# Graph network on one core: the attention's per-node scores kept in SBUF and spread to the edges inside the pass, and the last convolution's node layer in another order

## The chip, the cores and the metric

The kernel runs on one core of one Trainium2 chip. A core has a matrix engine (PE), a vector engine (DVE), a scalar engine (ACT), a general engine (POOL), and a queue engine (SP) that issues DMAs. The metric is device time in microseconds (us) from the first to the last instruction of one execution, with what lies around it. A difference under about 0.2% is what a measurement of this kernel can't tell from none.

## The reference, cut to what matters

Four graph layers run one after the other on 12500 nodes with 128 features and 200000 edges that are sorted by their target node `dst`; behind each stands a layer norm over `x + layer(x)`. The change touches the seam between layer L2 (two graph convolutions) and layer L3 (attention over edges).

```python
q, k, v = x @ Wq, x @ Wk, x @ Wv                      # 4 heads of 32
scores = einsum('ehd,hd->eh', q[src], a_q) + einsum('ehd,hd->eh', k[dst], a_k)
scores = where(scores >= 0, scores, 0.2 * scores)
scores = scores + sum(q[src] * embed_table[edge_type], -1)
ex     = exp(scores - segment_max(scores, dst)[dst])
out    = segment_sum(ex / segment_sum(ex, dst)[dst] * v[src], dst) @ Wout + bout
```

For each edge the score needs four numbers of its target node, `k[dst]` times `a_k`, one for each head. They are called kd here. How kd comes from the nodes to the edges is what is changed. The kind of an edge (0, 1 or 2) picks one of three products with the embedding.

## The kernel before

All stages run in order, with a barrier between blocks: setup, node table "L0 messages", a pass by source, node layer L0, message pass, L1, edge pass E2, node table L2a, edge pass E3, node layer L2b, attention setup, attention pass, attention border, node layer L3. Within a stage every engine has its own program, written out by hand, and semaphores tie them. There is no scheduler.

Nodes lie in 98 columns of 128. A node stage works on 14 windows of 7 columns (`WB = 7`, `NWIN = 14`). Edges lie in 1568 tiles of 128 (`TE = 128`, `NT = 1568`). The attention pass works on halves of 16 tiles (`HB = 16`), 98 halves in all. In a tile, edges with the same target form a run; `ranks` holds for each edge the number of its run in the tile, and runs have places in one long list over all tiles (`tile_place` is a tile's first place, `place` a node's).

**Node layer L2b.** POOL gathers the sums of E3 for each node (L1069, 98 gathers). For window k DVE adds them up (`update`, L1204 to L1208), ACT applies relu (L1163), DVE takes mean and variance (`norm`, L1246 to L1251), ACT takes the root (L1168), DVE makes scale and shift (L1257, L1258), ACT writes the normed rows `nx` in seven instructions (L1172), PE turns them (L1118), ACT copies the turned rows (L1177), PE multiplies by Wv and by the score weights (L1125, L1127: fourteen products in f32), and DVE copies the results out of PSUM (L1272 to L1274), which the code calls `table`. In DVE's program `table(k - 1)` stands between variance and scale of window k. The kd columns go to `kd_node` (L1273), and behind its gathers POOL scatters `kd_node` to `kd_edge` in DRAM, 98 scatters that write 16 bytes for each node at the place of its first edge (L1076).

**Attention setup.** It loads `kd_edge`, the starts of runs, the edge kinds and, through 13 more gathers (L2143), the kd of each row's first run. DVE fills each run with its first value by scans (L2175), PE turns the result (L2194, L2195), and DVE writes `kd_T` and three masks of the kinds `kind_T` (L2179, L2182), 13 times.

**Attention pass.** In each half POOL issues 16 gathers of source rows (L2240) into a ring of three buffers. DVE picks the kind's product with the masks (L2267), adds `kd_T` (L2273), PE turns the scores (L2311), DVE scans for the maximum in each run (L2282 to L2286), ACT takes the exponent (L2337), PE turns it back (L2317, L2318), DVE weights the gathered rows (L2292) and hands POOL its next indices (L2298), and PE sums runs with one-hot matrices (L2327: 16 products of f32, each in two parts), which ACT moves out of PSUM and SP stores. DVE builds the one-hot matrices of the next half (L2260) right behind.

At the start the stage "L0 messages" also fills `kd_edge` with zeros by one DMA from ACT's queue (L923), and the setup works out `spot`, the scatter's index.

## Time and profile before

| | |
|---|---|
| median of 3 runs | 12285.85 us (12284.65 to 12287.38) |
| the profiled execution, its own time | 12286.41 us |
| its span, first to last instruction | 12284.7 us |
| mean granted clock of PE | 0.722 of full speed |
| POOL busy | 8401.7 us, 68% |
| PE, PE weight loads, DVE, ACT busy | 52%, 40%, 40%, 25% |
| L2b's first gather, attention setup's first DMA | at 9643.55, at 9913.11 us |
| attention pass, first gather to last | 10025.45 to 11984.41 us |

A busy share is a mean over stages with different limits, so the table says only that no engine is full over the whole. What bounds a stage is read from its own stretch. Durations below are of the one profiled execution. A granted clock of 0.5 is 1.2 GHz, 1.0 is 2.4 GHz.

### The profile page before, as it was taken

Reading aid. Unit: us, or ns where it says so; the run is one execution under the profiler, and the core shown is the slowest. Engines: PE = TensorE matmul, PEld = TensorE weight load, DVE = VectorE, ACT = ScalarE, POOL = GpSimd, SP = SyncE. Lnnn points to the kernel's source line nnn. Section 1 sums busy time; section 2 is a strip of 40 time slices with the busy share of each in tenths; the row PEclk is TensorE's granted clock in tenths of the full one; section 3 lists DMA queues with packets and bytes.
Section 4 is the critical chain, followed back from the end, with each engine's and each line's share of the span. In section 5 each row is a group of like instructions: output and inputs, shape, how many; then the busy total and the mean of one; then the engine's idle time right before and its main releaser. Section 6 shows DMA issues by size and latency. Waiting matters only on the chain. (4 is left out here: it accounts for less than half of the span.)

```text
span 12284.7 us, 146053 instructions
## 1 busy us (share of the span) xinstructions
PE 6449.0 (52%) x33894; PEld 4921.5 (40%) x33894; DVE 4907.7 (40%) x13977; ACT 3019.1 (25%) x5509; POOL 8401.7 (68%) x9102
## 2 busy tenths in 40 slices
PE   1366666678699999953333333333333423333333
PEld 1244444478455555543333333333333313333332
DVE  6355555554465655641111112111111424343344
ACT  4122222211554544531111110111111202222123
POOL 3677777744177777757777776777777647777773
PEclk6688888899899999975555556555555556666665
DMA  5733333367344444443333334333333533433433
GB/s 188 170 104 104 104 104 104 104 217 232 98 132 136 131 132 135 131 122 106 104 107 104 104 107 112 104 106 105 104 107 104 138 63 115 119 115 115 119 115 82
DMA packets 1153415, 1474.85 MB, mean 120 GB/s; under 512 B 408364, under 2 KB 893906, under 8 KB 1103137
## 3 DMA queue, kind: packets, MB, share of 16 engines
q1 hardware_dynamic: 871696, 894.29, 23.2%
q0 software_dynamic: 274944, 575.97, 17.3%
q10 hardware_dynamic: 6672, 3.41, 0.1%
q8 instruction: 42, 0.69, 0.0%
q14 instruction: 61, 0.49, 0.0%
HBM read 818.37 MB, written 654.59 MB: 120 GB/s over the span
## 5 line engine op out<-in xcount | busy, mean ns | idle before, releaser
L1350 POOL DMA_INDIRECT E_got<-table,E_idx x3136 | 2958.3, 943 | 1023.4 <-issue 955.1
L1385 PE MATMUL ps<-E_got,E_onehot 128*128 128x128 f32 x6272 | 1463.2, 427 | 2479.4 <-DMA E_got<-table,E_idx 2454.6
L1385 PEld LDWEIGHTS ps<-E_got,E_onehot 128*128 128x128 f32 x6272 | 1358.1, 329 | 2584.5 <-issue 2584.5
L1901 POOL DMA_INDIRECT m_got<-table,idx x1568 | 1483.2, 946 | 711.4 <-issue 475.7
L1617 POOL DMA_INDIRECT by_source<-to_send,pos_i x1568 | 1528.2, 975 | 489.3 <-issue 457.2
L2240 POOL DMA_INDIRECT a_got<-table,a_idx x1568 | 1482.3, 945 | 534.1 <-issue 477.6
L1361 DVE COPY E_idx<-src_T 128x8 int32 (+1 forms) x392 | 92.9, 237 | 3182.3 <-PE ps L1385 3181.5
L1407 ACT ACTIVATE E_sums<-ps 128x512 f32<-128x512 f32 x784 | 468.0, 597 | 3482.6 <-PE ps L1385 3482.6
L2327 PE MATMUL ps<-a_msg,a_onehot 128*128 128x136 f32 x3136 | 646.3, 385 | 353.5 <-DVE a_msg L2292 299.9
L2327 PEld LDWEIGHTS ps<-a_msg,a_onehot 128*128 128x128 f32 x3136 | 593.9, 281 | 401.9 <-issue 323.7
L1553 PE MATMUL ps<-of_bucket,up_to 128*128 128x400 bf16 x392 | 163.2, 416 | 777.7 <-DVE of_bucket L1505 692.7
L2013 DVE TENSOR_TENSOR m_got<-m_got,ps 128x512 f32<-128x512 f32 x392 | 269.7, 688 | 726.4 <-DMA m_got<-table,idx 571.1
L1556 PE MATMUL ps<-carry,pick_last 128*128 128x400 f32 x784 | 535.2, 777 | 0.0
L1728 PE MATMUL ps<-g_rows,g_onehot 128*128 128x130 f32 x3968 | 471.6, 278 | 92.8 <-ACT g_part L1691 62.5
L1728 PEld LDWEIGHTS ps<-g_rows,g_onehot 128*128 128x128 f32 x3968 | 453.2, 192 | 111.2 <-issue 111.0
L1913 PE MATMUL ps<-m_got,m_onehot 128*128 128x128 f32 x3136 | 455.8, 289 | 79.0 <-ACT m_got L1971 69.0
L1365 DVE TENSOR_TENSOR E_onehot<-ps,E_rank 128x1016 f32<-128x1016 f32 x392 | 476.9, 1217 | 14.3
L2346 ACT ACTIVATE a_sums<-ps 128x272 f32<-128x272 f32 x784 | 311.3, 397 | 688.4 <-PE ps L2327 673.4
L1521 DVE TENSOR_TENSOR s_picked<-ps,of_bucket 128x400 f32<-128x400 f32 x392 | 225.3, 575 | 635.0 <-ACT carry L1588 417.3
L1913 PEld LDWEIGHTS ps<-m_got,m_onehot 128*128 128x128 f32 x3136 | 381.7, 192 | 180.4 <-issue 178.2
L1572 PE MATMUL ps<-rows_in,turned_hot 128*128 128x128 f32 x3136 | 396.5, 280 | 107.4 <-ACT turned_hot L1592 105.6
L1553 PEld LDWEIGHTS ps<-of_bucket,up_to 128*128 128x128 bf16 x392 | 38.9, 99 | 1032.5 <-issue 1032.5
(431 smaller groups left out, 12577.7 us busy)
## 6 DMA issues: line engine op xcount, KB each, us to landing
runs<-E_sums SPq DMA_DIRECT2D x196, 1024.0 KB
g_rows<-by_source SPq DMA_DIRECT2D x124, 1056.0 KB
runs<-a_sums SPq DMA_DIRECT2D x98, 1088.0 KB
rows_in<-by_run SPq DMA_DIRECT2D x1568, 64.0 KB
runs<-m_sums SPq DMA_DIRECT2D x98, 1024.0 KB
E_got<-table,E_idx POOLq DMA_INDIRECT x3136
ea<-edge_attr SPq DMA_DIRECT2D x97, 512.0 KB
by_source<-valid SPq DMA_DIRECT2D x1, 27456.0 KB
```

The source lines that it names most:

```text
L1350: nc.gpsimd.indirect_dma_start(got[:, v, t, :], None, tab_in, bass.IndirectOffsetOnAxis(ap=idx4[:, v, t:t + 1], axis=0)).then_inc(gathered ...
L1365: nc.vector.tensor_tensor(onehot[:, v, :, 0:TE - 1], numbers[:, 0:TE - 1].unsqueeze(1).to_broadcast([TE, UT, TE - 1]), rank4[:, v, :].unsq ...
L1385: ins = nc.tensor.matmul(bank(2 * (v % 2) + t // 4)[:, (t % 4) * F:(t % 4 + 1) * F], onehot[:, v, t, :], got[:, v, t, :], start=True, stop ...
L1407: nc.scalar.activation(sums[:, s, first:first + 4, :].rearrange("p t f -> p (t f)"), bank(2 * (v % 2) + q), ACT.Copy).then_inc(evacuated[0 ...
L1556: nc.tensor.matmul(cum(q), pick_last[:, :], carry[:, :].unsqueeze(1).to_broadcast([TE, 4, BUCKETS]), start=False, stop=True).then_inc(cum_ ...
L1572: ins = nc.tensor.matmul(bank(4 + q)[:, t * F:(t + 1) * F], turned_hot[:, q, t, :], rows_in[:, v, 4 * q + t, :], start=True, stop=True)
L1617: nc.gpsimd.indirect_dma_start(by_source, bass.IndirectOffsetOnAxis(ap=pos_i[:, v, t:t + 1], axis=0), to_send[:, v, t, :], None).then_inc( ...
L1728: ins = nc.tensor.matmul(out_of(v % 2, g), onehot[:, v, g, k, :], rows_in[:, v, g, k * AW:k * AW + SUM_W], start=k == 0, stop=k == GTS - 1)
L1901: nc.gpsimd.indirect_dma_start(got[:, v, t, :], None, tab_in, bass.IndirectOffsetOnAxis(ap=idx4[:, v, t:t + 1], axis=0)).then_inc(gathered ...
L1913: ins = nc.tensor.matmul(bank(5 + r % 2)[:, t * F:(t + 1) * F], onehot[:, r, t, :], got[:, r // 2, (r % 2) * GT + t, :], start=True, stop= ...
L2240: nc.gpsimd.indirect_dma_start(got[:, g, t, :], None, table3, bass.IndirectOffsetOnAxis(ap=idx3[:, g, t:t + 1], axis=0)).then_inc(gathered ...
L2327: ins = nc.tensor.matmul(bank(4 + q % 4)[:, (t % 2) * RW:(t % 2 + 1) * RW], onehot[:, s, t, :], msg[:, s, t, :], start=True, stop=True)
```

## The change

Nothing of kd goes through DRAM any more. Five edits belong together.

1. In L2b the kd of a window is split into three bf16 parts whose sum is the f32 value (`kd_parts`). A one-hot matrix in bf16 says which run of its column's list each node is (`of_place`, a comparison of `in_run` with the numbers 0 to 127, which lie in PSUM). PE multiplies the two, so that kd stands in the order of places (`by_place`), and ACT copies it, 128 places for each of the seven columns, to a computed address of a long SBUF row (`kd_place`, 12 partitions). The address comes from `first_place`, eight numbers that ACT loads into registers for each window. The copies of one window follow each other by a wait, since each overwrites the padding of the one before.
2. The order of L2b's engines changes: relu of window k + 1 stands before `nx` of window k, `table(k - 1)` on DVE stands behind scale and shift of window k, the copy of the Wv product moves from DVE to ACT (`keep_values`). Sums are formed in place, and `x` is loaded in a ring of four windows.
3. The scatter, the zero fill, `spot` and the attention setup are gone.
4. In the attention pass, PE loads 16 places into registers in each half, reads 128 columns of `kd_place` at each (`run_kd`, 16 small matmuls that also turn them), ACT copies the result (`kd_run`), and PE multiplies it by 16 one-hot matrices `run_hot` (`edge_kd`, 16 small matmuls). DVE makes `run_hot` from the ranks, which SP loads from DRAM, spread to all 128 partitions (1 MB for each half), and sums the three parts (`kd`). The work for half n + 1 stands in half n, between the turned exponents and the large products.
5. The edge kinds are loaded, turned and kept as bf16 numbers in L2a; the setup stores the ranks to DRAM.

```diff
@@ setup
+            sp.dma_start(ranks_d.rearrange("(c p) k -> p c k", p=128), ranks[:, :, :]).then_inc(setup_dma.sem, 16)
@@ node_table, L0 messages, ACT
-                    act.dma_start(kd_edge[0:NCH * TE * TE, :].rearrange("(p a e) h -> p a (e h)", p=128, a=rest),
-                                  zeros[:, 0:TE].unsqueeze(1).to_broadcast([128, rest, TE])).then_inc(window_in[0].sem, 16)
@@ node_table, L2a, PE behind the last product
+                    for k in range(NCH):
+                        ins = nc.tensor.transpose(bank(k // 4)[:, (k % 4) * TE:(k % 4 + 1) * TE], type_f[:, k, :], ident[:, :])
@@ node_layer, L2b, PE
+                def by_place(k):
+                    pe.wait_ge(kd_ready.sem, kd_ready.at(k + 1))
+                    if k:
+                        pe.wait_ge(kd_kept.sem, kd_kept.at(WB * k))
+                    for j in range(WB):
+                        ins = nc.tensor.matmul(ps[0:3 * H, j * TE:(j + 1) * TE], kd_parts[:, k % 2, j, :, :].rearrange(
+                            "p k h -> p (k h)"), of_place[:, k % 2, j, :], start=True, stop=True)
+                    ins.then_inc(kd_placed.sem, 1)
                     if has_table:
                         table(k)
+                    if kind == "L2b" and k:
+                        by_place(k - 1)
@@ node_layer, L2b, ACT
+                def keep_places(k):
+                    _, at = nc.values_load_multi_w_load_instructions(first_place[0:1, k, :], engines=(mybir.EngineType.Activation,),
+                                                                     min_val=0, max_val=N)
+                    act.wait_ge(kd_placed.sem, kd_placed.at(k + 1))
+                    for j in range(WB):
+                        nc.scalar.activation(kd_place[:, bass.ds(at[j], TE)], ps[0:3 * H, j * TE:(j + 1) * TE], ACT.Copy
+                                             ).then_inc(kd_kept.sem, 1)
+                        act.wait_ge(kd_kept.sem, kd_kept.at(WB * k + j + 1))
@@ node_layer, L2b, DVE in norm(k)
+                    if kind == "L2b":
+                        if k >= 2:
+                            dve.wait_ge(kd_placed.sem, kd_placed.at(k - 1))
+                        nc.vector.tensor_tensor(of_place[:, k % 2, :, :], numbers.unsqueeze(1).to_broadcast([NP, WB, TE]),
+                                                in_run[:, columns(k)].unsqueeze(2).to_broadcast([NP, WB, TE]), ALU.is_equal)
@@ node_layer, L2b, POOL
-                        for w in range(NW):
-                            nc.gpsimd.indirect_dma_start(kd_edge, bass.IndirectOffsetOnAxis(ap=spot[:, w:w + 1], axis=0),
-                                                         kd_node[:, w, :], None).then_inc(gathered[2].sem, 16)
@@ attention_pass, PE, called for n + 1 behind the turned exponents of half n
+                def kd_of_edges(n):
+                    _, places = nc.values_load_multi_w_load_instructions(
+                        tile_place[0:1, bass.ds(n * HB, HB)], engines=(mybir.EngineType.PE,), min_val=0, max_val=N)
+                    for t, at in enumerate(places):
+                        ins = nc.tensor.matmul(run_kd[:, t * 3 * H:(t + 1) * 3 * H], kd_place[:, bass.ds(at, TE)], pick_part[:, :],
+                                               start=True, stop=True)
+                    ins.then_inc(run_kd_ready.sem, 1)
+                    pe.wait_ge(hot_ready.sem, hot_ready.at(n + 1))
+                    pe.wait_ge(run_kd_out.sem, run_kd_out.at(n + 1))
+                    for t in range(HB):
+                        ins = nc.tensor.matmul(edge_kd[:, t * 3 * H:(t + 1) * 3 * H], run_hot[:, t, :],
+                                               kd_run[:, t * 3 * H:(t + 1) * 3 * H], start=True, stop=True)
```

The next rows are ACT's program in one window of L2b before, with what each row waits for.

```order
L1163 ACTIVATE L2b_res<-L2b_res 128x896 [waits product_out]
L1168 ACTIVATE L2b_std<-L2b_mv,eps_ln 128x7 [waits variance]
L1172 ACTIVATE L2b_nx<-L2b_res,L2b_drift,L2b_std 128x128 [waits stored1,scaled]
L1172 ACTIVATE L2b_nx<-L2b_res,L2b_drift,L2b_std 128x128 x6
L1177 ACTIVATE L2b_turned<-ps 128x896 [waits normed_turned]
```

And now, in a window from 2 on. `L1232` is the copy of the Wv product, `L1212` loads the eight numbers, and each `L1216` pair is a wait (`hid_ready` counts the copies) with a copy; seven stand where two are shown.

```order
L1244 ACTIVATE L2b_std<-L2b_mv,eps_ln 128x7 [waits variance]
L1226 ACTIVATE L2b_agg<-L2b_agg 128x896 [waits product_out]
L1250 ACTIVATE L2b_nx<-L2b_agg,L2b_drift,L2b_std 128x128 [waits stored1,scaled]
L1250 ACTIVATE L2b_nx<-L2b_agg,L2b_drift,L2b_std 128x128 x6
L1232 ACTIVATE L2b_tab<-ps 128x7x128 [waits tab_stored0,table_product]
L1212 TENSOR_LOAD first_place
L1212 ISA x16
L1216 ISA [waits ea_out]
L1216 ACTIVATE kd_place<-ps 12x128
...
L1259 ACTIVATE L2b_turned<-ps 128x896 [waits normed_turned,hid_ready]
```

Behind `nx` and ahead of the turned rows' copy there now stand the product's copy, the register load with its 16 register instructions, and seven copies that wait for each other.

DVE's program from a window's sums of squares on, before, where `L1272` to `L1274` are `table` of the window before:

```order
L1251 BN_AGGR L2b_mv<-L2b_stats 128x2 [waits norm_chain]
L1251 BN_AGGR L2b_mv<-L2b_stats 128x2 x6
L1272 COPY L2b_tab<-ps 128x7x128 [waits tab_stored0,table_product]
L1273 COPY kd_node<-ps 128x28
L1274 COPY L2b_tab<-ps 128x7x16
L1257 RECIPROCAL L2b_std<-L2b_std 128x7 [waits deviation,variance]
L1258 SCALAR_TENSOR_TENSOR L2b_drift<-L2b_mv,L2b_std 128x7 [waits norm_chain]
L1204 TENSOR_TENSOR L2b_res<-L2b_agg,L2b_own 128x896 [waits rows_gathered5,window_in1,nodes_in5,normed]
L1206 TENSOR_TENSOR L2b_res<-L2b_res,dinv 128x896 [waits update_chain]
```

And now, with the comparison `L1344`, whose wait `ea_out` counts `by_place` of the windows before, and the six instructions of the splitting (`L1367` to `L1372`):

```order
L1337 BN_AGGR L2b_mv<-L2b_stats 128x2 x6
L1344 TENSOR_TENSOR of_place<-ps,in_run 128x896 [waits ea_out]
L1348 RECIPROCAL L2b_std<-L2b_std 128x7 [waits deviation,variance]
L1349 SCALAR_TENSOR_TENSOR L2b_drift<-L2b_mv,L2b_std 128x7 [waits norm_chain]
L1367 COPY kd_rest<-ps 128x28 [waits tab_stored0,table_product]
L1368 CAST kd_parts<-kd_rest 128x7x4 [waits dve_chain]
L1369 TENSOR_TENSOR kd_rest<-kd_rest,kd_parts 128x28 [waits dve_chain]
L1370 CAST kd_parts<-kd_rest 128x7x4 [waits dve_chain]
L1371 TENSOR_TENSOR kd_rest<-kd_rest,kd_parts 128x28 [waits dve_chain]
L1372 CAST kd_parts<-kd_rest 128x7x4 [waits dve_chain]
L1373 COPY L2b_tab<-ps 128x7x16
```

The table's part moved behind scale and shift, and the comparison with its wait on PE came in ahead of them.

PE's program in one half of the attention pass, before:

```order
L2311 MATMUL ps<-ident,score 64x128 [waits ea_out]
L2313 REGISTER_ALU
L2314 REGISTER_ALU [waits msg_out]
L2315 REGISTER_ALU [waits hid_out]
L2317 MATMUL ps<-ident,ex 128x64 [waits ef_ready]
L2318 MATMUL ps<-ident,top_start 128x64
L2320 ISA
L2325 ISA [waits msg_out,onehot_ready0]
L2327 MATMUL ps<-a_msg,a_onehot 128x136 [waits evacuated0]
L2327 MATMUL ps<-a_msg,a_onehot 128x136 x7
```

And now, where `agg_scaled` counts `run_hot` and `x_turned_out` counts ACT's copy; PE turns the exponents right ahead of the first row, and at the dots stand 15 more pairs like the last one above them.

```order
L2334 ISA
L2334 TENSOR_LOAD tile_place
L2334 ISA x32
L2337 ISA
L2337 MATMUL ps<-pick_part,kd_place 128x12
...
L2341 REGISTER_ALU [waits agg_scaled]
L2344 MATMUL ps<-kd_run,run_hot 128x12 [waits x_turned_out]
L2344 MATMUL ps<-kd_run,run_hot 128x12 x15
L2365 ISA
L2370 ISA [waits msg_out,onehot_ready0]
L2372 MATMUL ps<-a_msg,a_onehot 128x136 [waits evacuated0]
```

Between the turned exponents and the large products there came a load of 16 numbers, 32 register instructions, and 32 small matmuls.

## Rows read from the trace of the kernel before

**Rows 1.** Busy time of each engine in 500 us of the attention pass.

```profile
core 0: us, PE busy (x) PEld busy (x) DVE busy (x) ACT busy (x) POOL busy (x), PEclk, DMA share, GB/s
10500.00:11000.00 500.00, 185.12 (x883) 161.34 (x884) 199.30 (x400) 102.44 (x255) 378.09 (x401) 0.66 0.39 116
```

**Rows 2.** Gathers of the pass: ns min/median/max, first and last start, idle ahead.

```profile
L2240 POOL DMA_INDIRECT a_got<-table,a_idx x1568: 940/944/1065, 10025.5 to 11984.4; - x196
  issue: 477.6, 1567
```

**Rows 3.** One half: start us, us busy, engine, line, tiles, [idle ahead <-releaser].

```profile
11007.31 0.59 DVE L2267 TENSOR_TENSOR picked<-a_got,kind_T 128x64 f32<-128x64 f32 x3 [9.29 <-DMA a_got<-table,a_idx]
11009.14 0.39 PE L2311 MATMUL ps<-ident,score 128*64 128x128 f32 x1 [8.00 <-DVE score L2276]
11012.37 2.29 DVE L2292 TENSOR_TENSOR a_msg<-a_got,ps 128x2048 f32<-128x2048 f32 x1 [1.32 <-ACT a_msg L2339]
11014.91 3.99 PE L2327 MATMUL ps<-a_msg,a_onehot 128*128 128x136 f32 x16 [3.12 <-DVE a_msg L2292]
11019.38 2.12 PE L2327 MATMUL ps<-a_msg,a_onehot 128*128 128x136 f32 x16 [0.49 <-ACT a_sums L2346]
11027.59 0.59 DVE L2267 TENSOR_TENSOR picked<-a_got,kind_T 128x64 f32<-128x64 f32 x3 [9.71 <-DMA a_got<-table,a_idx]
```

**Rows 4.** A register instruction of PE's sequencer in that half.

```profile
L2320 PEldq FUSED_REGOPS  x1: 42/42/42, 11011.4 to 11011.4; - x1
```

**Rows 5.** SP's register loads: one of eight values, five of twenty.

```profile
L1483 SPq FUSED_REGOPS  x8: 147/147/159, 488.5 to 490.3; - x8
L1483 SPq TENSOR_LOAD <-tile_place x1: 527/527/527, 488.0 to 488.0; - x1
L846 SPq TENSOR_LOAD <-last_rows_i x5: 1541/1731/1872, 322.3 to 450.3; - x5
```

**Rows 6.** Fourteen bf16 matmuls of the setup.

```profile
142.96 1.16 PE L684 MATMUL ps<-is_unit,is_ten 128*80 128x80 bf16 x14 [19.13 <-DVE is_unit L615]
```

**Rows 7.** Node layer L2b: window 1's table copy, then a later cycle.

```profile
9700.21 1.09 DVE L1272 COPY L2b_tab<-ps 128x896 f32<-128x896 f32 x1 [2.20 <-PE ps L1127]
9835.47 1.09 DVE L1272 COPY L2b_tab<-ps 128x896 f32<-128x896 f32 x1 [2.19 <-PE ps L1127]
9837.18 2.80 ACT L1172 ACTIVATE L2b_nx<-L2b_res,L2b_drift,L2b_std 128x128 f32<-128x128 f32 x7 [3.56 <-DVE L2b_drift L1258]
9841.83 0.92 ACT L1177 ACTIVATE L2b_turned<-ps 128x896 f32<-128x896 f32 x1 [1.84 <-PE ps L1118]
9842.80 0.80 PE L1125 MATMUL ps<-w_Wv,L2b_turned 128*128 128x128 f32 x2 [1.00 <-ACT L2b_turned L1177]
```

**Rows 8.** L2b's last scatter, the setup's last instruction, the pass's first gather.

```profile
9901.39 0.96 POOL L1076 DMA_INDIRECT kd_edge<-kd_node,spot  x1 [0.30 <-issue]
10023.45 0.38 DVE L2182 TENSOR_SCALAR kind_T<-ps 128x32 f32<-128x32 f32 x3
10025.45 0.94 POOL L2240 DMA_INDIRECT a_got<-table,a_idx  x1 [56.53 <-DVE a_idx L2250]
```

**Rows 9.** L0 messages: the zero fill, SP's loads and first store.

```profile
kd_edge<-zeros ACTq DMA_DIRECT2D x1, 3328.0 KB, 22.2
291.98 27.30 SPq L742 DMA_DIRECT2D L0m_in<-x  x13
329.19 6.30 SPq L850 DMA_DIRECT2D by_source<-zeros  x7
```

**Rows 10.** Setup: the store of marks, the next block's first instruction.

```profile
51.41 1.23 SPq L378 DMA_DIRECT2D starts_d<-marks  x1
62.10 1.39 POOL L406 MEMSET ranks<- 1x1568 f32 x1 [37.87 <-POOLq L331]
```

**Rows 11.** The last table of L2a, the first instruction of E3.

```profile
7638.11 1.09 DVE L973 TENSOR_TENSOR L2a_tab<-ps,dinv 128x896 f32<-128x896 f32 x1 [0.47 <-PE ps L897]
7642.83 0.29 DVE L1339 COPY ps<-iota_run 128x128 f32<-128x128 f32 x1 [3.62 <-PEq L835]
```

More of the change, by code:

```diff
@@ L1025, in res_of, with _ @@
         def res_of(k):
[L1026 removed]
+            return agg[:, columns(k), 0:F] if in_place else res[:, k % RING, :, :]
         with nc.Block() as block:
+            if kind == "L2b":
+                @block.gpsimd
+                def _(pool):
+                    nc.gpsimd.iota(of_partition[:, :], pattern=[[0, 1]], base=0, channel_multiplier=1,
+                                   allow_small_or_imprecise_dtypes=True)
             @block.vector
             def _(dve):
+                if kind == "L2b":
+                    nc.vector.tensor_copy(pick_part[:, :], ident[0:3 * H, 0:3 * H])
+                    nc.vector.tensor_copy(numbers, iota_run[:, :])
                 if not whole(x_in, NWIN - 1):
@@ L1042, in _ @@
                     sp.wait_ge(c["dve_setup"].sem, c["dve_setup"].at(1))
-                for k in range(NWIN):
-                    load_nodes(sp, xb[:, columns(k), :], x_in, k, nodes_in[k].sem)
+                for k in range(XR):
+                    load_nodes(sp, x_of(k), x_in, k, nodes_in[k].sem)
                     if k < 2 and has_own:
@@ L1136, in _ @@
                         table(k)
+                    if kind == "L2b" and k:
+                        by_place(k - 1)
+                if kind == "L2b":
+                    by_place(NWIN - 1)
             @block.scalar
@@ L1174, in _ @@
                     ins.then_inc(c["normed"].sem, 1)
+                    if kind == "L2b" and k:
+                        keep_values(k - 1)
+                        if k > 1:
+                            keep_places(k - 2)
                     if has_table:
@@ L1183, in update @@
                     ch = Chain(dve, update_chain, per_update, k)
-                    now, xk = res_of(k), xb[:, columns(k), :]
-                    if k >= RING:
+                    now, xk = res_of(k), x_of(k)
+                    if k >= RING and kind != "L2b":
                         dve.wait_ge(c["normed"].sem, c["normed"].at(k - RING + 1))
@@ L1245, in norm @@
                             dve.wait_ge(nodes_in[k].sem, nodes_in[k].at(16 * moves(x_in, k)))
-                        ch.link(nc.vector.tensor_tensor(now, now, xb[:, columns(k), :], ALU.add))
+                        ch.link(nc.vector.tensor_tensor(now, now, x_of(k), ALU.add))
                     for j in range(WB):
@@ L1260, in norm @@
                     assert ch.n == per_norm, (kind, ch.n)
+                    if k and kind == "L2b":
+                        table(k - 1)
                 def table(k):
@@ L2354, in load, with load_ranks @@
                         sp.dma_start(mark[h * HB:(h + 1) * HB, s, :], starts_d[halves(i, s), :]).then_inc(loaded[s].sem, 16)
-                load(0, 0)
-                load(0, 1)
+                def load_ranks(i, s):
+                    sp.dma_start(ranks_in[:, s, :], ranks_d[halves(i, s), :].rearrange("t e -> (t e)").partition_broadcast(TE)
+                                 ).then_inc(ranks_loaded[s].sem, 16)
+                for s in range(2):
+                    load_ranks(0, s)
+                    load(0, s)
                 with sp.Fori(0, NPASS - 1) as i:
```

282 lines of the change are left out of this document (147 added, 135 removed).

## Prediction

> **What bounds the kernel now.** I read the busy time by stretches first, since the change puts new work into two stages and takes one away. In the attention pass POOL is busy 378.09 us of 500, DVE 199.30, PE 185.12, at a mean clock of 0.66; the DMA engines are at 0.39 [rows 1]. 378 of 500 looks like slack, but the view of POOL's gathers says otherwise: a gather takes 944 ns, all of POOL's idle time ahead of them is "issue", and it never waits for another engine [rows 2]. So the pass is 1568 gathers in a row, 1958.9 us, 1.249 us each: 20.0 us for a half of 16 tiles, 98 halves. The timeline of one half shows the rest: DVE waits 9.29 and 9.71 us for the gathers [rows 3]. Nothing that stays inside those gaps costs anything.
>
> L2b is the other place. It is a closed chain: window 1's table copy starts at 9700.21, window 11's at 9835.47, so a window takes 13.53 us. In it, from the end of the products: DVE's copies of 1.3 us and scale and shift of 0.42 (`nx` starts 1.71 behind the copy), `nx` 2.80 in seven, PE's turning 1.85, the turned copy 0.92, and the products, 13.53 less 7.33 = 6.2 [rows 7]. Behind it POOL's scatters run to 9901.39 and the attention setup to 10023.45; the first gather goes at 10025.45 [rows 8].
>
> **The pass, part by part.** Call the start of the picks t = 0. DVE gets `run_hot`, 2048 columns like `a_msg`'s 2.29 us, and the sum of parts, some 0.4, near a pick's size. It stands in idle time, of which 1.32 us lie ahead of `a_msg`, so `a_msg` ends near 8.7 instead of 7.35, and DVE is done over 6 us ahead of the next gathers' landing [rows 3]. Cost nothing; without that cover 98 × 2.7 = 265 us.
>
> PE is the question, because 32 small matmuls and a register load stand ahead of the large products in a program that runs in order. The exponents are turned at t = 4.5 (4.04 now, and the sum of parts ahead). Then:
> - The load of 16 numbers. SP's load of eight takes 0.527 us and of twenty 1.731 [rows 5]; between them I take 1.1 (0.9 to 1.5).
> - Register instructions: SP needs 1.8 us from the first to the eighth value, 0.257 each, so 16 take 4.1 [rows 5]. PE's own such instruction took 42 ns where SP's took 147 [rows 4, 5]. With 0.15 for a value it would be 2.4; I keep SP's, since it is the only row of a whole load.
> - 16 matmuls at a register's address: a register instruction of 0.042 [rows 4], one more like it, and 0.083 for the matmul and its weights (1.16 us for 14 bf16 ones of 80 columns [rows 6]): 0.17 each, 2.7.
> - ACT's copy and two handovers, 0.5.
> - 16 matmuls at fixed addresses, 0.1 each (0.083 and wider weights): 1.6 (1.3 to 2.1).
>
> Sum 10.0, so with the handover the large products start near t = 15.0 instead of 7.6. They take 3.99 and 2.12 with a gap of 0.48, 6.6 in all [rows 3]: the two groups have equal work, so the first ran near 1.2 GHz and the second near 2.4. The end is t = 21.6. The next half's scores reach PE at 20.0 + 1.83 + 0.4, with a little handover 22.4. Slack 0.8 us. If PE needs 17.3 to 20.9 us for what I give 19.2, that is −1.1 to +2.8. I take the middle: the pass keeps 20.0 us for a half. In the last half nothing hides the 15.0 − 7.6 = 7.4 us by which the large products start later; I take +6, since they may find the clock higher by then.
>
> The ranks add 1 MB for each half to the transfers. 0.39 of the engines moves 116 GB/s [rows 1], so 1 MB is about 3.5 us of all engines, starting near t = 6 and over long before the last gather of the half is issued near 18.5. Cost 0; the share would go to about 0.55.
>
> Here a rule bears on the case. The Trainium skill, "Runtime: NRT & Kernel Launch", section "Instruction fetch mechanics", says that a TENSOR_LOAD costs about 200 ns for each register even in bulk. By it 16 registers would be 3.2 us and PE 2.1 us longer, which would speak against this change. The trace disagrees: eight took 0.527, 66 ns each, and twenty 87 ns each [rows 5]. None of these rows is PE's own, though.
>
> **L2b, part by part.** Copies of seven pieces go from DVE to ACT and wait for each other, and DVE's comparison waits for `by_place` of two windows back. That one stands in PE's program behind the products of window k − 1, so a new ring closes: products(k − 1), `by_place` 1.0 (seven bf16 matmuls at 0.083 [rows 6] and handovers), comparison 1.1 (896 columns like the copy's 1.09 [rows 7]), scale and shift 0.45, `nx` 2.80, and on ACT the Wv copy 0.95, the register load, the seven kept copies, the turned copy 0.95, then the products 6.2. The register load is 0.53 + 8 × 0.257 = 2.6 [rows 5], of which the Wv copy covers 0.9: 1.7. A kept copy is 0.40, as one of `nx`'s seven, and its wait 0.13 (DVE to PE took 0.25 from the end of `a_msg` to the large products, ACT to PE 0.05 from the turned rows to the products [rows 3, 7]): 3.7. PE's turning is hidden behind these. Sum 18.85, with one more handover 19.0 (17.3 to 20.5) against 13.53. What is queued behind ACT's self-waits is the turned copy, and PE's products wait for it.
>
> From 9700.2, twelve windows: 9700.2 + 12 × 19.0 = 9928.2 for the last products. Behind them the Wv copy 0.95, registers 1.7, window 12's kept copies 3.7, `by_place` 1.0, registers partly covered 1.5, copies 3.7: 12.6, so 9940.8. The scatters' tail and the whole setup are gone. The pass's first gather came 1.6 us behind the setup's last instruction [rows 8]; with 1.4 now, 9942.2. Against 10025.45 that is −83.2 us: the longer ring loses 66, while the time from the last products to the first gather falls from some 163 to 14.
>
> **The small edits.** In "L0 messages" the 3.3 MB fill, which lands in 22.2 us, ran beside the loads; SP issues these to 319.28 and its first store comes at 329.19, 9.9 later [rows 9]. Half to all of that gap can be the fill's: −8.5 (−5 to −10.5). The store of ranks (0.85 MB, 2.9 us at the rate above, its issue like the 1.23 of `marks`) delays the block that starts at 62.10 [rows 10]: +3.5 (0 to 5). The setup loses three links of a chain: −0.4. The kinds' thirteen transposes and four copies in L2a stand in the 3.63 us between the last table's end and E3's first instruction, and behind the last product [rows 11]: +1. Constants ahead of L2b's block: +0.7.
>
> **Sum.** 3.5 − 0.4 − 8.5 + 1 + 0.7 − 83.2 + 0 + 6 = −80.9. The profiled execution's own time is 12286.41, 0.56 above the median: 12286.4 − 80.9 = 12205.5, and 12205 against the median.
>
> **The rivals.**
> 1. *PE binds the pass a little.* The slack of 0.8 us is smaller than its error. For: clock at 0.66, registers at SP's pace. With 0.5 us too much, 98 × 0.5 = +49: 12254 (12230 to 12290). Against: PE's own register instruction is faster. Chance 0.16.
> 2. *The other side: PE's sequence of scores, register load, small and large products outgrows POOL's half by over 0.85 us.* From there 98 × 0.85 = 83 eats the whole gain. If the small matmuls leave the clock low throughout, the large products take 2 × 3.99 + 0.5 = 8.5 instead of 6.6, a half becomes 21.1 us, and the sum +108: 12313. If the load took the 2.1 us more that a dearer price for each register gives, a half is 21.3 and the sum +127: 12331; the rule cited above would do this. For: PE idles under the load, and the large products that start behind idle time took 3.99 [rows 3]. Against: those also started behind 3.12 us of idle time, and the second group still came to 2.12. Chance 0.12, 0.05 of it for the load.
> 3. *The change doesn't do to L2b what I say:* the waits in the new ring are hidden, a window stays at 13.5 to 15 us, and −56 to −77 come on top: 12128 to 12149. For: each part has a double buffer. Against: the comparison names `by_place` of the window before last, and PE's order puts it behind products. Chance 0.07.
> 4. *The ring in L2b is longer*, above 20.5: each further us is 12. At 22 it is 12241. Chance 0.03.
>
> **How the numbers follow.** The forecast has 0.62, own range 12178 to 12230: L2b ±15 to 20, the fill and store ±4, the tail ±4. A measurement of this kernel tells no difference below 0.2%, 24.6 us, so "same" is 12261 to 12310. Faster: 0.62, 0.10 of rivals 3 and 4, 0.11 of rival 1, together 0.83; same: 0.05 of rival 1 and 0.02 of rival 2, 0.07; slower: the rest of rival 2, 0.10. The range 12165 to 12268 leaves out rival 2, most of 3 and the upper end of 1, some 0.2.
>
> **What would show it.** The steps hold if the first gather of the pass starts near 9942, L2b's windows are 19 us apart with the comparison waiting for PE and the turned copy behind the kept copies, and the gathers of the pass still wait for nothing but issue, 20.0 us for a half, with the large products some 15 us behind the picks. The first store of "L0 messages" should come near 321 and the block of 62.10 near 65.6. The prediction is wrong if POOL waits in the pass for indices or buffers (rivals 1 and 2; then I look at the clock and at the time from the turned exponents to the first large product), or if the windows of L2b are near 14 or above 21 us apart.

## The result, and the profile after

The changed kernel takes 12145.1 us in the median of four runs (12142.64 to 12149.2), the kernel before 12285.25 (four runs now); the ratio is 0.9887 with a 95% interval of 0.9872 to 0.9902. That is 140 us less. Forecast was 12205, a gain of 80.9, with a range down to 12165: right in direction, short by 60 us, and below the range.

The span of the profiled execution is 12140.9 us against 12284.7. From the first starts of the same instructions in both traces, it divides like this:

| stretch | before | after | change | forecast |
|---|---|---|---|---|
| start to the first load of "L0 messages" | 291.98 | 292.42 | +0.4 | +3.1 |
| to the first scatter of the pass by source (510.5, now 503.6) | 218.5 | 211.2 | −7.3 | −8.5 |
| to L2b's first load (9642.9, now 9634.2) | 9132.4 | 9130.6 | −1.8 | +1.7 |
| to the first gather of the attention pass (10025.5, now 9883.3) | 382.6 | 249.1 | −133.5 | −83.2 |
| to its last gather (11984.4, now 11839.4) | 1958.9 | 1956.1 | −2.8 | 0 |
| to the end | 300.3 | 301.5 | +1.2 | +6 |

The changed kernel has 9127.6 to 9132.4 in the third row in three traces, so its −1.8 is no more than traces differ. Fifty of the missing 63 us lie in one row, L2b with what follows it. The pass comes first all the same, since the greatest danger was seen there. The gathers of the pass (as in [rows 2]; durations in ns, minimum, median, maximum, then first and last start):

```profile
L2253 POOL DMA_INDIRECT a_got<-table,a_idx x1568: 940/944/1004, 9883.3 to 11839.4; - x196
...
  issue: 477.6, 1567
```

They still wait for nothing but issue. The busy time by engine in the same 500 us of the pass, which answers to [rows 1]:

```profile
core 0: us, PE busy (x) PEld busy (x) DVE busy (x) ACT busy (x) POOL busy (x), PEclk, DMA share, GB/s
10500.00:11000.00 500.00, 233.06 (x1680) 204.82 (x1680) 262.00 (x450) 112.22 (x282) 378.09 (x401) 0.66 0.53 169
```

PE has gone from 185.12 to 233.06 us, DVE from 199.30 to 262.00, the DMA engines from 0.39 to 0.53, and POOL stands at 378.09 to the hundredth. One half in the timeline, as in [rows 3] (start, us busy, engine, line, operation, tiles, idle ahead and what ended it):

```profile
10504.00 0.61 DVE L2290 SCALAR_TENSOR_TENSOR picked<-kind_T,a_got 128x64 f32<-128x64 f32 x3 [7.51 <-DMA a_got<-table,a_idx]
...
10506.24 0.27 PE L2355 MATMUL ps<-ident,score 128*64 128x128 f32 x1 [2.48 <-DVE score L2301]
...
10508.47 0.31 PE L2362 MATMUL ps<-ident,top_start 64*128 64x64 f32 x1
...
10510.59 2.28 DVE L2318 TENSOR_TENSOR a_msg<-a_got,ps 128x2048 f32<-128x2048 f32 x1
...
10514.34 1.98 PE L2337 MATMUL ps<-pick_part,kd_place 12*128 12x12 bf16 x16 [5.56 <-issue]
...
10516.91 0.57 PE L2344 MATMUL ps<-kd_run,run_hot 128*128 128x12 bf16 x16 [0.60 <-ACT kd_run L2382]
...
10517.34 3.92 PE L2372 MATMUL ps<-a_msg,a_onehot 128*128 128x136 f32 x16
...
10521.75 2.12 PE L2372 MATMUL ps<-a_msg,a_onehot 128*128 128x136 f32 x16 [0.49 <-ACT a_sums L2399]
...
10523.92 0.61 DVE L2290 SCALAR_TENSOR_TENSOR picked<-kind_T,a_got 128x64 f32<-128x64 f32 x3 [7.82 <-DMA a_got<-table,a_idx]
...
10526.15 0.27 PE L2355 MATMUL ps<-ident,score 128*64 128x128 f32 x1 [2.28 <-DVE score L2301]
```

The large products L2372 start 13.3 us behind the picks and end at 10523.87, 2.3 us before the next scores want PE at 10526.15 (the idle time in brackets there says 2.28). And PE's sequencer in this half, the load of 16 numbers with its register instructions, which answers to [rows 4, 5]:

```profile
L2334 PEldq FUSED_REGOPS  x17: 60/146/151, 10508.4 to 10514.0; - x17
...
L2334 PEldq TENSOR_LOAD <-tile_place x1: 1106/1106/1106, 10508.5 to 10508.5; - x1
```

The load took 1.106 us. The register instructions of the 16 values ("REGOPS") stand behind it for 4.4 us from the start of the first to the end of the last, 0.28 each, and the first small matmul starts 0.2 us after them.

Now L2b, one window from `by_place` to `by_place` (PE, ACT and DVE; it answers to [rows 7]):

```profile
9808.63 0.63 PEld L1175 LDWEIGHTS ps<-of_place,kd_parts 128*12 128x12 bf16 x7
...
9809.58 1.09 DVE L1344 TENSOR_TENSOR of_place<-ps,in_run 128x896 bf16<-128x896 f32 x1 [5.16 <-PE ps L1175]
...
9811.01 2.80 ACT L1250 ACTIVATE L2b_nx<-L2b_agg,L2b_drift,L2b_std 128x128 f32<-128x128 f32 x7 [5.42 <-DVE L2b_drift L1349]
...
9813.72 0.90 ACT L1232 ACTIVATE L2b_tab<-ps 128x896 f32<-128x896 f32 x1
...
9814.52 2.54 ACT L1216 ACTIVATE kd_place<-ps 12x128 f32 x7
...
9817.08 0.92 ACT L1259 ACTIVATE L2b_turned<-ps 128x896 f32<-128x896 f32 x1
...
9818.06 0.79 PE L1165 MATMUL ps<-w_Wv,L2b_turned 128*128 128x128 f32 x2 [2.43 <-ACT L2b_turned L1259]
...
9825.09 1.09 DVE L1344 TENSOR_TENSOR of_place<-ps,in_run 128x896 bf16<-128x896 f32 x1 [5.15 <-PE ps L1175]
```

From comparison (9809.58) to comparison (9825.09) are 15.51 us, and each row starts where the one above it ends: this is the ring that was forecast, but it was to be 19.0 us long. What isn't in it is ACT's register load:

```profile
L1212 ACTq FUSED_REGOPS  x8: 147/147/152, 9811.7 to 9813.3; - x8
...
L1212 ACTq TENSOR_LOAD <-first_place x1: 544/544/544, 9811.1 to 9811.1; - x1
```

It runs from 9811.1 to 9813.4 (the last register instruction starts at 9813.3), while the engine beside its sequencer is busy with `nx` (9811.01 to 9813.81). The last two windows' copies and the first gather:

```profile
9871.08 0.92 ACT L1232 ACTIVATE L2b_tab<-ps 128x896 f32<-128x896 f32 x1 [6.25 <-PE ps L1167]
...
9873.56 1.41 ACT L1216 ACTIVATE kd_place<-ps 12x128 f32 x4 [1.56 <-issue]
...
9878.88 2.55 ACT L1216 ACTIVATE kd_place<-ps 12x128 f32 x7 [2.50 <-issue]
...
9883.27 0.94 POOL L2253 DMA_INDIRECT a_got<-table,a_idx  x1 [111.15 <-DVE a_idx L2271]
```

Behind the last products the load does show, as 1.56 and 2.50 us ahead of the copies, for there ACT has nothing else to do.

### The profile page after: what moved, and what is told of

Its sections match the earlier page's. It is cut to its first block and busy times, and to the rows that moved or that the text cites. A ratio compares the mean times of both kernels' runs of the same rounds, so it can differ in the third digit from the quotient of the medians.

```text
span 12140.9 us, 158951 instructions
## 1 busy us (share of the span) xinstructions
PE 6627.7 (55%) x37108; PEld 5081.8 (42%) x37109; DVE 5137.7 (42%) x14142; ACT 3102.2 (26%) x5721; POOL 8294.3 (68%) x8992
## 5 line engine op out<-in xcount | busy, mean ns | idle before, releaser
L2372 PE MATMUL ps<-a_msg,a_onehot 128*128 128x136 f32 x3136 | 609.4, 369 | 47.7 <-ACT a_sums L2399 47.7
L2372 PEld LDWEIGHTS ps<-a_msg,a_onehot 128*128 128x128 f32 x3136 | 563.6, 268 | 75.9 <-ACT a_sums L2399 75.9
L2337 PE MATMUL ps<-pick_part,kd_place 12*128 12x12 bf16 x1584 | 194.8, 185 | 570.5 <-issue 570.4
```

Of the source, the lines that this page charges most:

```text
L2372: ins = nc.tensor.matmul(bank(4 + q % 4)[:, (t % 2) * RW:(t % 2 + 1) * RW], onehot[:, s, t, :], msg[:, s, t, :], start=True, stop=True)
```

## The experiments

All are edits of the changed kernel, except changed_again and changed_third, which are that kernel itself. Times are medians, with that of the kernel before on the same chip, since chips differ by up to 20 us.

| run | time | kernel before there | ratio, 95% interval |
|---|---|---|---|
| compare_behind | 12107.97 | 12279.93 | 0.9861, 0.9844 to 0.9877 |
| three_buffers | 12109.55 | 12279.93 | 0.9861, 0.9845 to 0.9877 |
| loads_twice_act | 12169.44 | 12279.93 | 0.9912, 0.9895 to 0.9928 |
| fixed_addresses | 12131.49 | 12279.93 | 0.9881, 0.9864 to 0.9897 |
| fill_back | 12164.41 | 12299.3 | 0.9891, 0.9874 to 0.9907 |
| eight_more_pe | 12371.2 | 12299.3 | 1.0062, 1.0045 to 1.0078 |
| sixteen_more_pe | 12627.34 | 12299.3 | 1.0269, 1.0251 to 1.0286 |
| behind_and_three | 12119.79 | 12299.3 | 0.9855, 0.9839 to 0.9872 |
| eight_more_late_store | 12297.42 | 12297.47 | 1.0001, 0.9992 to 1.0011 |
| sixteen_more_late_store | 12547.09 | 12297.47 | 1.0200, 1.0183 to 1.0218 |
| changed_again | 12159.92 | 12297.47 | 0.9889, 0.9873 to 0.9906 |
| three_again | 12118.86 | 12297.47 | 0.9854, 0.9838 to 0.9871 |
| eight_windows_ahead | 12149.51 | 12279.78 | 0.9894, 0.9877 to 0.9910 |
| changed_third | 12142.92 | 12279.78 | 0.9887, 0.9871 to 0.9904 |

### What closes L2b's ring

```diff
@@ compare_behind: node_layer, DVE, norm(k)
-                    if kind == "L2b":
-                        if k >= 2:
-                            dve.wait_ge(kd_placed.sem, kd_placed.at(k - 1))
-                        nc.vector.tensor_tensor(of_place[:, k % 2, :, :], ... )
                     ... reciprocal, drift ...
+                    (the same four lines)
                     if k and kind == "L2b":
                         table(k - 1)
```

> Edit of the changed kernel: in L2b the comparison that makes of_place, with its wait for by_place, moves behind scale and shift in DVE's program. Theory A (the ring of 15.51 us runs through this wait: products, by_place, comparison, scale, nx, Wv copy, kept copies, turned copy): nx of window k may then run beside the products of k - 1. ACT's ring alone is 10.7 us; the loop over two windows through DVE (comparison 1.1, splitting 1.5, update 4.5, sum and statistics 3.2, scale 0.7, nx 2.8, ACT 4.3, products 6.1, by_place 1.0, over two) gives 12.7, so windows 12.7 us apart, 12 x 2.8 = 34 us less than the changed kernel, near 12111. Theory B (ACT's seven copies, each with its wait, and the register load set the pace whatever DVE waits for): windows stay at 15.5, no change.

L2b's stretch, first load to the pass's first gather, fell from 249.1 to 214.3 us. In the timeline of this run:

```profile
9748.04 2.78 ACT L1250 ACTIVATE L2b_nx<-L2b_agg,L2b_drift,L2b_std 128x128 f32<-128x128 f32 x7
...
9749.88 1.09 DVE L1350 TENSOR_TENSOR of_place<-ps,in_run 128x896 bf16<-128x896 f32 x1 [2.08 <-PE ps L1175]
```

`nx` starts 1.8 us ahead of the comparison that it used to follow, and only the comparison waits for `by_place`. Windows are 12.99 and 12.23 us apart in turn, 12.6 in the mean against 12.7 expected.

```diff
@@ three_buffers: node_layer, L2b
-            of_place = sb("of_place", [NP, 2, WB, TE], BF16, at=buf)
+            of_place = sb("of_place", [NP, 3, WB, TE], BF16, at=buf)
-                        if k >= 2:
-                            dve.wait_ge(kd_placed.sem, kd_placed.at(k - 1))
+                        if k >= 3:
+                            dve.wait_ge(kd_placed.sem, kd_placed.at(k - 2))
```

(and `k % 3` where `of_place` is written and read)

> Edit of the changed kernel: of_place has three buffers in place of two, so the comparison waits for by_place of the window before; it stays ahead of scale and shift. Theory A: the wait is over before the comparison comes, and the loop through DVE gives 12.2 us a window, 12 x 3.3 = 40 us less, near 12105. Theory B: no change, 15.5. If this and the moved comparison come out alike, it is the wait that counts and not the 1.1 us of the comparison.

> The changed kernel with three buffers of of_place, once more, to compare it with the changed kernel on one chip. Theory A: 35 to 38 us faster than the changed kernel (first load of L2b to the pass's first gather 211 against 249 us). Rival: the difference of the first runs was the chip's, and it is under 10 us here.

> The changed kernel as it is, on the same chip as the next one. Its ratio to the kernel before should be 0.9887 again; the windows of L2b 15.5 us apart, loads of numbers in the pass 1.1 us.

Twice the same outcome. On one chip the three buffers took 12118.86 and the changed kernel 12159.92, 41 us more; of that 38.5 lie in L2b's stretch (249.8 against 211.3). In the run three_again:

```profile
9744.67 0.55 PEld L1167 LDWEIGHTS ps<-score_w,L2b_turned 128*128 128x128 f32 x2
...
9746.07 2.80 ACT L1250 ACTIVATE L2b_nx<-L2b_agg,L2b_drift,L2b_std 128x128 f32<-128x128 f32 x7
...
9756.90 1.06 DVE L1344 TENSOR_TENSOR of_place<-ps,in_run 128x896 bf16<-128x896 f32 x1
...
9758.30 2.80 ACT L1250 ACTIVATE L2b_nx<-L2b_agg,L2b_drift,L2b_std 128x128 f32<-128x128 f32 x7
```

The comparison stands ahead of `nx` as in the changed kernel, but has no idle time in brackets any more, and a window takes 12.23 us. So it is the wait that cost, not the 1.1 us of the comparison.

> Edit of the changed kernel: of_place with three buffers, and the comparison behind scale and shift. Theory A: the loop through DVE no longer holds the comparison ahead of nx nor its wait: 11.2 to 12.2 us a window, 40 to 52 us less than the changed kernel, 12093 to 12105. Theory B: 15.5, no change.

Both edits together give 211.1 us for the stretch, no more than the three buffers alone. What then sets the 12.2 us was worked out ahead as the loop through DVE over two windows; the length agrees, but no run took that loop apart.

### What the registers and the copies cost

```diff
@@ loads_twice_act: node_layer, ACT, keep_places(k), ahead of the wait for by_place
+                    _, more = nc.values_load_multi_w_load_instructions(first_place[0:1, k, :], ... )
@@ fixed_addresses: the same function
-                    _, at = nc.values_load_multi_w_load_instructions(first_place[0:1, k, :], ... )
-                        nc.scalar.activation(kd_place[:, bass.ds(at[j], TE)], ...
+                        nc.scalar.activation(kd_place[:, (k * WB + j) * TE:(k * WB + j + 1) * TE], ...
```

> Edit of the changed kernel: ACT loads the eight numbers of a window twice ahead of the kept copies. In the changed kernel the load starts with nx (9811.1, nx at 9811.01) and its last register instruction is at 9813.3, while the copies start at 9814.5. Theory A (ACT's sequencer loads while nx runs, and 1.1 us of cover is left): the second load takes 2.4 us, of which 1.3 show in each window: 12 x 1.3 = 16 us, and some 5 us behind the last products, +21, near 12166. Theory B (the prediction's picture, the load stands in the ring at its full length less the Wv copy): 2.6 us each, 14 x 2.6 = +36, near 12181.

> Edit of the changed kernel: the kept copies go to fixed addresses, column by column, and ACT loads no numbers in L2b; kd then stands in other places of the row than the pass reads, so the scores are other ones. Theory A (loads hidden under nx): windows stay 15.5 us apart, and only the two gaps behind the last products, 1.6 and 2.4 us, go: -3 to -4, near 12141. Theory B (loads in the ring): 1.7 us a window, -20 and more, 12120 or less.

With two loads ACT's timeline reads:

```profile
9822.61 2.80 ACT L1252 ACTIVATE L2b_nx<-L2b_agg,L2b_drift,L2b_std 128x128 f32<-128x128 f32 x7 [6.86 <-DVE L2b_drift L1351]
...
9825.32 0.90 ACT L1234 ACTIVATE L2b_tab<-ps 128x896 f32<-128x896 f32 x1
...
9827.54 2.55 ACT L1218 ACTIVATE kd_place<-ps 12x128 f32 x7 [1.33 <-issue]
```

Now 1.33 us of idle time stand ahead of the copies, and windows are 16.96 us apart: the second load shows 1.45 us of its 2.4, near the 1.3 that the cover of 1.1 left over. At its full length a load would have shown 2.4.

Without any load:

```profile
9803.24 1.09 DVE L1342 TENSOR_TENSOR of_place<-ps,in_run 128x896 bf16<-128x896 f32 x1 [4.65 <-PE ps L1175]
...
9808.17 2.04 ACT L1214 ACTIVATE kd_place<-ps 12x128 bf16<-12x128 f32 x7
...
9818.25 1.09 DVE L1342 TENSOR_TENSOR of_place<-ps,in_run 128x896 bf16<-128x896 f32 x1 [4.65 <-PE ps L1175]
```

Windows are 15.01 us apart, 0.5 less. None of it is the load: the seven copies now take 2.04 us where they took 2.54. The wait of each for the last one is still there, so an address from a register costs 0.07 us a copy: each copy is as long as before (0.27), but in the changed kernel a register instruction of 0.04 stands ahead of it, and the next copy starts 0.38 us behind the one before, not 0.30. I had expected nothing there; L2b's stretch came out 10.4 us shorter, 12 × 0.5 and the two gaps at the end.

### What the pass has to spare

```diff
@@ eight_more_pe (sixteen_more_pe: HB in place of HB // 2): attention_pass, PE, kd_of_edges(n)
                     _, places = nc.values_load_multi_w_load_instructions( ... )
+                    _, more = nc.values_load_multi_w_load_instructions(
+                        tile_place[0:1, bass.ds(n * HB, HB // 2)], engines=(mybir.EngineType.PE,), min_val=0, max_val=N)
```

> Edit of the changed kernel: in the pass PE loads eight numbers more in each half, ahead of its small matmuls. The cost is 0.53 + 8 x 0.277 = 2.75 us. Theory A (PE is free for 2.3 us ahead of the next scores, 10523.87 to 10526.15): it outgrows POOL's half by 0.5 us, 98 x 0.5 = +45, near 12190; the gathers then show a wait. Theory B (other room, since the buffers decouple PE from POOL or the clock rises with less idle time): no change.

> Edit of the changed kernel: the same with a second load of all sixteen numbers, 1.11 + 16 x 0.277 = 5.5 us in each half. Theory A: 5.5 less 2.3 = 3.2 us a half, 98 x 3.2 = +315, near 12460. Theory B (PE isn't what binds, or only a part of the load shows): under +100.

Both were far off: 2.15 and 4.8 us a half (12160 for the changed kernel on this chip, 0.9887 times the kernel before) where 0.5 and 3.2 were expected. The loads of numbers of the first of them, over the whole pass, sixteen (L2334) and eight (L2336):

```profile
L2334 PEldq TENSOR_LOAD <-tile_place x99: 1117/2645/3404, 9895.5 to 12072.7; - x99
L2336 PEldq TENSOR_LOAD <-tile_place x99: 587/591/604, 9901.6 to 12079.7; - x99
```

The added load costs its 0.59, but the old one, which stands ahead of it, went from 1.1 to 2.6 us. In the timeline (SP, PE, POOL):

```profile
10518.00 0.37 SPq L2426 DMA_DIRECT2D runs<-a_sums  x1
...
10519.45 0.22 PE L2364 MATMUL ps<-ident,top_start 64*128 64x64 f32 x1
...
10525.20 0.94 POOL L2253 DMA_INDIRECT a_got<-table,a_idx  x1 [3.06 <-DVE a_idx L2324]
...
10529.83 0.32 PE L2339 MATMUL ps<-pick_part,kd_place 12*128 12x12 bf16 x2 [10.15 <-issue]
```

SP issues the store of a half's sums, 1.09 MB, at 10518.00, and the load of sixteen starts at 10519.5, 1.5 us later. Two of the 99 loads had no store ahead and took 1.12 and 1.29; the other 97 began 1.4 to 1.8 us behind a store and took 2.3 to 2.8, one of them, right behind a transfer of ranks as well, 3.40. In the changed kernel the same load mostly stands further behind the store:

```profile
L2334 PEldq TENSOR_LOAD <-tile_place x99: 1102/1109/2224, 9882.1 to 11849.2; - x99
```

Its length follows the distance. The 71 loads that began 3.5 us or more behind a store took 1.10 to 1.16, those 3.0 to 3.5 us behind up to 1.39, two at 2.76 us 1.62, and one at 2.0 us (10728.1) 2.22. One load at 11826.5 took 2.19; it began 3.0 us behind a store and 2.4 behind a transfer of ranks. So the store was moved away:

```diff
@@ eight_more_late_store, sixteen_more_late_store: attention_pass, SP, half n
                 wait z_ready(n + 1); load marks; wait hot_ready(n + 1)
+                store the sums of half n - 1
                 load_ranks
-                store the sums of half n
```

> Edit of the run with eight numbers more: SP stores a half's sums (1.09 MB) one half later, behind the wait for the next run_hot, so that it doesn't run while PE loads its numbers. There the load of sixteen took 2.6 us wherever a store had been issued 1.4 to 1.8 us before it, and 1.1 where 3.5 us or more lay between. Theory C (the store slows the register load, and PE has 2.3 us of room): the load is 1.1 again, PE needs 17.6 + 2.75 + 0.3 = 20.7 us for a half, 98 x 0.7 = +69 against the changed kernel, near 12215. Theory D (PE has only 0.5 us of room, and the longer load is only a consequence of waiting): still near 12371.

> Edit of the run with sixteen numbers more, with the same late store. Theory C: 17.6 + 5.5 + 0.3 = 23.4 us a half, 98 x 3.4 = +333, near 12478. Theory D: near 12627 as before the edit.

The loads in the first of them:

```profile
L2334 PEldq TENSOR_LOAD <-tile_place x99: 1102/1106/3252, 9905.1 to 12001.6; - x99
L2336 PEldq TENSOR_LOAD <-tile_place x99: 590/1487/1691, 9911.2 to 12008.6; - x99
```

The load of sixteen is back at 1.106; only the last two, with a store 1.5 us ahead of them again, took 3.25 and 2.37. Now the eight, which PE loads 3.3 us behind the moved store and 2.7 behind the ranks, take 1.49 where they took 0.59. So a large transfer under way slows a load of numbers. The store does it by itself; how much of the eight's 0.9 us is the ranks' is not shown, but it is hardly the store's alone, since 3.3 us behind a store alone sixteen numbers took under 1.4, and here, behind both, 1.92. Neither theory named the total of the run with eight (12215 and 12371 against 12297), since neither had the eight slowed. The room is 2.3 us, as theory C had it: what PE does more in a half, less 2.3, gives the total of all four runs.

| run | more in a half | less 2.3, × 98 | against the changed kernel |
|---|---|---|---|
| eight_more_pe | 1.54 + 0.59 + 2.2 = 4.3 | 200 | 211 |
| sixteen_more_pe | 1.54 + 1.11 + 4.4 = 7.1 | 466 | 467 |
| eight_more_late_store | 1.49 + 2.2 = 3.7 | 136 | 138 |
| sixteen_more_late_store | 1.92 + 4.4 = 6.3 | 394 | 387 |

(In the last, the second load of sixteen had a median of 1.917 us.) The traces say the same without the totals: from half to half PE's turning of the scores is 20.00 us apart in the changed kernel, and in these runs, in the order of the table, 22.17, 24.78, 21.33 and 23.89, where the second column less 2.3 gives 22.0, 24.8, 21.4 and 24.0. POOL then waits for the indices (the 3.06 us in its row of this half), which DVE writes behind a message that waits for scores, and these for PE.

### The fill, and the start of L2b

```diff
@@ fill_back: node_table, L0 messages, ACT, ahead of all else (and the wait for it at the stage's end)
+                    act.dma_start(kd_edge[0:NCH * TE * TE, :].rearrange( ... ), zeros[:, 0:TE] ... ).then_inc(window_in[0].sem, 16)
@@ eight_windows_ahead: node_layer
-        XR = 4 if kind == "L2b" else NWIN
+        XR = 8 if kind == "L2b" else NWIN
```

> Edit of the changed kernel: the 3.3 MB fill with zeros stands again in L0 messages, on ACT's queue, and nothing reads it. Theory A (the fill and the loads of x share the DMA engines, and the stage waits for the loads): +7.5 to +9.6, the amount by which the blocks behind this stage came earlier in the changed kernel; near 12153. Theory B (those 7 to 9 us come from elsewhere, from the setup): within 2 us of the changed kernel.

The first store by SP in this run, and in behind_and_three, which has no fill and ran on the same chip:

```profile
329.99 5.20 SPq L861 DMA_DIRECT2D by_source<-zeros  x6
```

```profile
319.97 6.04 SPq L860 DMA_DIRECT2D by_source<-zeros  x7
```

The first store comes 10 us later with the fill, the last one of this stage 6.3 (490.1 against 483.8), and the first scatter of the pass by source 7.0 (522.9 against 515.9). In the medians the total is 44.6 us longer, of which 38.0 are the L2b stretch: 6.6 us for the fill. It is theory A, and some 7 of the 8.5 us forecast. This pair counts for more than the −7.3 of the first table, for from chip to chip that row differs by more (211.2 to 223.4 in the changed kernel).

> Edit of the changed kernel: x of L2b is loaded in a ring of eight windows, not four, so that twice as much (3.6 MB) is asked for at the start. In the kernel before all fourteen were asked for, the DMA engines were full for 40 us, and window 1's products ended 57.3 us behind the stage's first load; in the changed kernel 50.4. Theory E (the early loads of x hold up the gathers of the first windows): window 1's products end 2 to 5 us later than in the changed kernel, the later windows 15.5 us apart as before, so +2 to +5 in all. Rival (relu's earlier place in ACT's order, not the loads, gave the 6.9 us): 50.4 again, no change.

> The changed kernel on the same chip as the run with eight windows of x ahead: 50.4 us from the stage's first load to the end of window 1's products, and 249 us from there to the pass's first gather.

On one chip it is 12149.51 against 12142.92. The third window's comparison, which waits for the end of the second's products, comes 53.9 us behind the stage's first load with eight windows ahead, and 51.1 in the changed kernel; from the first load to the pass's first gather it is 251.7 against 249.0. So the loads of x do hold up the first windows, by 2.8 us for four windows more (the third comparison came at 51.1 to 52.0 in three traces of the changed kernel); the other 4 us of the total lie ahead of L2b, where the edit does nothing. The DMA share of ten microseconds shows what the ring of four frees, first in the changed kernel:

```profile
core 0: us, PE busy (x) PEld busy (x) DVE busy (x) ACT busy (x) POOL busy (x), PEclk, DMA share, GB/s
9653.00:9663.00 10.00, 0.00 (x0) 0.00 (x0) 8.46 (x21) 1.81 (x3) 7.86 (x8) 0.50 0.19 50
```

and in the kernel before:

```profile
9653.00:9663.00 10.00, 0.00 (x0) 0.00 (x0) 4.37 (x4) 0.69 (x1) 7.56 (x9) 0.50 1.15 290
```

## Why the prediction was right in direction and 60 us short

**What bounds the kernel.** Right. The pass is a row of gathers, and work put on DVE and PE costs nothing while it stays in their gaps.

**The pass.** The cost of 0 was right, with more room than forecast: 2.3 us, not 0.8. The load of 16 numbers was met (1.1, measured 1.106) and the registers nearly (4.1, measured 4.4), although they came from SP's rows. Over-sized were the matmuls: 2.7 forecast and 1.98 measured for those at register addresses, 1.6 and 0.43 for those at fixed ones, that is 0.03 for a matmul of 12 columns, where the price was taken from 0.083 for ones of 80 columns [rows 6]. The large products took 3.92 and 2.12, as before [rows 3], with a granted clock of 0.52 and 1.00, so rival 2's low clock throughout did not come. Its other form fell too: sixteen registers took 1.106 us, 69 ns each. The rule weighed in the prediction, about 200 ns for each register (the Trainium skill, "Runtime: NRT & Kernel Launch", section "Instruction fetch mechanics"), would make 3.2 us of it; the traces don't agree, not even where a store slows the load (2.6 us, 165 ns each). But that page of the Trainium skill gives its figure for the loads that the runtime puts around a kernel, and these here read an SBUF tile, so they leave open whether it holds where the page means it. Rival 2's decision point is real though: once PE needs more than 2.3 us beyond this, each microsecond costs 98, and eight numbers more turned the gain into a loss (1.0062).

**L2b: the step that failed.** "The register load is 0.53 + 8 × 0.257 = 2.6, of which the Wv copy covers 0.9: 1.7." The length was nearly right (2.3 us, 9811.1 to 9813.4) but its place wrong. The sequencer issues `nx` and the Wv copy, whose waits are over by then, and loads the numbers while they run; 3.4 us of cover, not 0.9. The cost is 0, and it took a second load to make 1.45 us show. Next to it, "3.7" for the kept copies was too large: 2.54 with the wait included, 0.36 each. The copy itself takes 0.27 and had been given the 0.40 of a seventh of `nx`; the wait and the register instruction between two copies take 0.11, where 0.13 was put down for the wait. Handovers and overlaps make the rest:

| | forecast | measured |
|---|---|---|
| `by_place`, comparison, scale and shift, to `nx` | 2.55 | 2.4 |
| `nx`, to the Wv copy | 2.80 | 2.7 |
| Wv copy | 0.95 | 0.8 |
| register load | 1.7 | 0 |
| kept copies | 3.7 | 2.6 |
| turned copy, to the products | 0.95 | 1.0 |
| products, to `by_place` | 6.2, with a handover 6.35 | 6.1 |
| window | 19.0 | 15.5 |

3.5 us in each of 12 windows are 41.5 us; 1.7 of the 3.5 is the load, 1.1 the copies. The mechanism was right: the ring closes through DVE's wait for `by_place` (shown by compare_behind and three_buffers). Rival 3 named 13.5 to 15 us and that the waits would be hidden. The waits weren't, and windows are 15.5 us apart once the ring runs; that the total falls into its 12128 to 12149 is luck. Those bounds count fourteen windows, where the prediction's own sum has twelve; with twelve they are 12139 to 12157.

**The start and end of L2b.** Window 1's products end 50.4 us behind the stage's first load, not 57.3 (in the kernel before they end just ahead of the copy at 9700.21 [rows 7]): 6.9 us that the prediction didn't have, for it carried the old start over. It had listed the ring of four windows of x as part of the change and given it no term. Four windows more cost 2.8 us; that the other four and relu's earlier place make up the rest is not shown. Behind the last products the forecast of 14.0 us was 12.3. Together 41.5 + 6.9 + 1.7 = 50.1 of the 50.3 us.

**Small terms.** The fill: 8.5 forecast, 7.3 in the trace and 6.6 with it put back. The store of ranks: +3.5 for the block that starts at 62.10 was 2.1 (64.16), and what follows took up 1.7 of it. The tail: the large products start 5.8 us later behind the picks in the last half, but their second group took 2.12 where it had taken 4.00, and the picks came 2.3 us earlier behind the last gather; +1.2 and not +6. The kinds in L2a: one row of casts and transposes in what was idle time, no cost seen. The pass is 2.8 us shorter from first to last gather, with the same median gather. 47 of the 1568 gathers took over 0.96 us before, together 2.9 us above the median, and four do now; what made them long is open. (The pass of fill_back had 1959.4 again, but with three such gathers and a median of 947 ns.) Two sums of the prediction are off by little: from a need of 17.3 to 20.9 us follow −0.9 to +2.7, not −1.1 to +2.8, and 4.5 + 10.0 is 14.5, so that 0.5 us of handover stands in its 15.0 beside the 0.5 in the list.

## What to carry to other kernels

Where an instruction of the sequencer stands behind others in the order, ask when it is issued, not when the ones ahead of it end: here a load of registers of 2.3 us cost nothing behind 3.4 us of instructions that were free to run, and two of them cost what went beyond. When a new wait appears in a row of engines, look for the buffer or the place in the order that would open the ring; here a third buffer was worth 41 us on top of the 140. And measure the room on an engine that is off the bound by adding work of known cost, for its trace shows the idle time but not what slows down once it is gone.

## What the hardware showed that was not expected

- A load of sixteen numbers into PE's registers took 1.1 us, and 2.3 to 2.8 where a 1.09 MB store had been issued 1.4 to 1.8 us before it. When the store was moved away it was 1.1 again, and a load of eight behind the moved store and 1 MB of ranks went from 0.59 to 1.49.
- A copy on ACT to an address in a register takes 0.07 us more than one to a fixed address, each waiting for the one before (2.54 against 2.04 us for seven).
- ACT's sequencer loads numbers while the engine works through instructions that were issued earlier; a load of 2.3 us cost nothing in each of 12 windows, and of a second one of 2.4 us 1.45 showed.
